# A graph layer on one core: 27 units and 22 GpSimd blocks instead of 24 and 25, with five units alone, another pacing of the ring, and 125-row DMAs split

**Profiler page.** How to read it: one execution, slowest core, us unless ns; L and a number is a source line. 1 busy time by engine, 2 the same in 40 slices (tenths; PEclk the granted TensorE clock), 3 DMA queues, 4 the chain that set the end, 5 groups by cost and what they waited for, 6 DMA issues and landing times.

```text
span 1616.5 us, 27433 instructions
## 1 busy us (share of the span) xinstructions
PE 1246.4 (77%) x9832; PEld 968.1 (60%) x9832; DVE 1014.1 (63%) x1881; ACT 639.3 (40%) x1305; POOL 772.2 (48%) x820
## 2 busy tenths in 40 slices
PE   0123161257989899899898998998999889989988
PEld 0111141145867677677676776776777667767767
DVE  3865232144776777677767776777677676867641
ACT  2723010032543354345433543454345434543443
POOL 0003433437655655565556555655564556555600
PEclk9756575578999999999999999999999999999999
DMA  4432111113233313331333133313331333123300
GB/s 140 142 132 73 30 58 47 30 30 112 55 91 100 104 43 93 99 105 45 93 100 106 42 92 99 105 46 92 100 106 42 93 99 100 49 90 103 92 22 11
DMA packets 75183, 129.73 MB, mean 80 GB/s; under 512 B 18652, under 2 KB 56922, under 8 KB 70730
## 3 DMA queue, kind: packets, MB, share of 16 engines
q1 hardware_dynamic: 48922, 73.35, 13.1%
q0 software_dynamic: 25856, 53.00, 13.0%
q10 hardware_dynamic: 274, 1.60, 0.4%
HBM read 114.78 MB, written 13.11 MB: 79 GB/s over the span
## 4 chain that ended last, share of the span: by engine, by line
PE 58%; DMA 26%; DVE 7%; issue 4%; POOL 3%; ACT 2%; another core or an unknown queue 0%; POOLq 0%; DVEq 0%; SPq 0%; ACTq 0%
PE banks L809 22%; PE banks L753 17%; DMA arena<-unit_codes 11%; DMA ring<-h_table,idx_all 8%; PE banks L674 6%; PE banks L823 5%; POOL ring L599 3%; DVE arena L1452 3%; PE banks L792 3%; DMA xin<-in_x_dram 3%; DMA unit_codes<-qlT 2%; DMA h_table<-xin 2%; PE banks L725 1%; PE banks L837 1%; PE banks L781 1%
## 5 line engine op out<-in xcount | busy, mean ns | idle before, releaser
L599 POOL DMA_INDIRECT ring<-h_table,idx_all x808 | 770.5, 954 | 763.6 <-PE banks L809 274.4
L1087 ACT CAST arena<-banks 128x512 f16<-128x512 f32 x600 | 334.8, 588 | 318.6 <-PE banks L753 312.7
L809 PE MATMUL banks<-dense,w 128*128 128x256 f32 (+1 forms) x1568 | 430.0, 393 | 23.4 <-DMA ring<-h_table,idx_all 23.2
L753 PE MATMUL banks<-xin,arena 125*128 125x256 f16 x2400 | 354.1, 286 | 113.6 <-DVE mean_rows L1491 95.1
L753 PEld LDWEIGHTS banks<-xin,arena 125*128 125x128 f16 x2400 | 234.4, 102 | 187.6 <-DVE mean_rows L1491 103.9
L809 PEld LDWEIGHTS banks<-dense,w 128*128 128x128 f32 x1568 | 272.0, 197 | 61.5 <-issue 24.2
L674 PE MATMUL banks<-ring,onehot 128*128 (+1 forms) x950 | 189.2, 294 | 98.0 <-issue 69.0
L1452 DVE TENSOR_SCALAR arena<-arena,code_ptr 128x768 f16<-128x768 f16 (+1 forms) x384 | 166.8, 486 | 152.7 <-DMA arena<-unit_codes 91.7
L674 PEld LDWEIGHTS banks<-ring,onehot 128*128 128x128 f16 x950 | 98.9, 104 | 159.8 <-issue 108.8
L1462 DVE TENSOR_TENSOR arena<-node,banks 128x768 f16<-128x768 f16 x192 | 176.3, 980 | 8.2 <-PE banks L770 8.2
L1066 ACT ACTIVATE dense<-banks,b2c 128x256 f32<-128x256 f32 (+1 forms) x196 | 93.9, 479 | 153.5 <-PE banks L809 153.5
(11 more groups left out here) (122 smaller groups left out, 943.3 us busy)
## 6 DMA issues: line engine op xcount, KB each, us to landing
arena<-unit_codes SPq DMA_DIRECT2D x24, 1600.0 KB, 8.3
ring<-h_table,idx_all POOLq DMA_INDIRECT x808, 2.5
xin<-in_x_dram SPq DMA_DIRECT2D x5, 1250.0 KB
h_table<-xin SPq DMA_DIRECT2D x5, 1250.0 KB
tblk<-h_table SPq DMA_DIRECT2D x48, 128.0 KB
xblk<-in_x_dram SPq DMA_DIRECT2D x48, 128.0 KB
out_dram<-dense SPq DMA_DIRECT2D x48, 128.0 KB
w<-in_L_gnn_W_dram SPq DMA_DIRECT2D x1, 1024.0 KB, 23.9
```

The costliest lines, as they stand in the source:

```text
L599: nc.gpsimd.indirect_dma_start(out=ring_tiles[:, t % RING, 0:2 * D], out_offset=None, in_=table, in_offset=bass.IndirectOffsetOnAxis(ap=id ...
L753: mm = nc.tensor.matmul(to, wide_l[0:TP, piece % WSLOTS, k, j, :], tab[0:TP, row_of(g, j), :], start=(j == 0), stop=(j == 1))
L809: mm = nc.tensor.matmul(l3_ps[c][:, 0:w], w2[:, q, c * P:(c + 1) * P], h2T[:, q, 0:w], start=(q == 0), stop=(q == HC - 1))
L1087: nc.scalar.copy(unit_msgs[:, 2 * pr:2 * pr + wide_of, 0:2 * D], unit_ps[pr % 2][:, 0:wide_of * 2 * D].rearrange("p (g d) -> p g d", d=2 * ...
```

**Old kernel.**

| what | value |
|---|---|
| time, median of 3 (lowest to highest) | 1621.32 us (1620.74 to 1627.52) |
| profiled execution: its own time / span of its trace | 1618.27 us / 1616.5 us |
| PE, DVE, ACT, POOL busy | 1246.4, 1014.1, 639.3, 772.2 us |
| gather of units, L753 PE MATMUL x2400 | 354.1 us busy |
| sum of units, L770 PE MATMUL x2400 | 149.5 us busy |
| segments of pool blocks, L674 PE MATMUL x950 | 189.2 us busy |
| layer 3, L809 PE MATMUL x1568 | 430.0 us busy |
| layers 2 and 4, L792 and L823 PE MATMUL x392 each | 109.5 and 102.4 us busy |
| ring gathers, L599 POOL x808 | 770.5 us busy |
| codes to HBM, L534: first and last start | 121.0 and 1527.0 us |
| codes back as broadcast, issue to landing, median of 24 | 8.3 us |
| share of the chain of waits: ring DMA, codes broadcast | 8%, 11% |
| mean busy share of the 16 DMA engines, 0 to 120 us | 0.41 |

**Task.**

```python
# x (12500, 128) f32; src, dst (200000,) int32, sorted by dst; H = 512
h = jnp.maximum(_layernorm(x), 0.0)
agg = segment_sum(h[src], dst, 12500)
deg = segment_sum(1, dst, 12500)
agg = agg / jnp.maximum(deg, 1.0)[:, None]
h1 = relu(agg @ Wg + h @ Ws + bg)          # 128 -> 128
h2 = tanh(h1 @ W1 + b1)                    # 128 -> 512
h3 = tanh(h2 @ W2 + b2)                    # 512 -> 512
out = x + h3 @ W3 + b3                     # 512 -> 128
```

**Patch.** There are 27 units and 22 pool blocks. Five periods (1, 2, 9, 15 and 21) hold a unit's dense layers alone; period 1 also sums the segments 0 and 1, and the first pool block's dense layers are in period 3. TensorE's opening is unit 0's gather, then the placing for unit 1 and the end of the period. A ring token is given by a helper that adds up an assumed time for each matmul and gives one when 3150 ns have passed and a pair of tiles is free; 12 pairs are open instead of 24, the wait for the landing before is gone, and pairs 6 to 11 wait for the codes of unit 0. VectorE finishes unit n before it matches the codes of unit n + 1, instead of after three of the first four matches. The loads of x and the stores of the table, 125 partitions each, are two DMAs of 112 and 13.

```diff
-EARLY_STEPS = 2
-DUO = 2
-OPEN_DUOS = 24
-PACED_DUOS = 52
+LOT = 2
+FIRST_LOTS = 6
+OPEN_LOTS = 12
+LOT_NS = 3150
-PB = 25
-PERIOD_STEPS = (2,) * 24
+PB = 22
+UNITS_ALONE = (1, 2, 9, 15, 21)
...
+    SPREAD = ((0, TP // 16 * 16), (TP // 16 * 16, TP))
...
+    PERIODS, ORDER = [((), [])], []
+    for n in range(1, UNITS):
+        pool = n - sum(alone <= n for alone in UNITS_ALONE)
+        if n == 1:
+            PERIODS.append(((0, 1), [PB]))
+        elif n in UNITS_ALONE:
+            PERIODS.append(((), [PB + n - 1]))
+        else:
+            PERIODS.append(((2 * pool, 2 * pool + 1), [pool - 1, PB + n - 1]))
...
             for c in range(TC):
-                sp.dma_start(xin[0:TP, c * ROWS:(c + 1) * ROWS], x_chunk[c]).then_inc(x_in[c], 16)
+                for lo, hi in SPREAD:
+                    sp.dma_start(xin[lo:hi, c * ROWS:(c + 1) * ROWS], x_chunk[c, lo:hi]).then_inc(x_in[c], 16)
...
-                sp.dma_start(t_chunk[c], tab[0:p, c * ROWS:c * ROWS + rows]
-                             ).then_inc(table_in[c % 2], 16)
+                for lo, hi in SPREAD:
+                    sp.dma_start(t_chunk[c, lo:hi], tab[lo:hi, c * ROWS:(c + 1) * ROWS]).then_inc(table_in[c % 2], 16)
...
-            for d in range(DUOS):
-                if 0 < d < PACED_DUOS:
-                    wait_for_landing(DUO * d - 1)
-                if d >= OPEN_DUOS:
-                    wait_alone(pool, duo_free, d - OPEN_DUOS + 1, issuing)
-                gather_duo(d)
+            for d in range(LOTS):
+                if d == FIRST_LOTS:
+                    pool.wait_ge(qlT_ready, 1)
+                elif d >= OPEN_LOTS:
+                    wait_alone(pool, lot_free, d - OPEN_LOTS + 1, issuing)
+                gather_lot(d)
...
+            def pace(mm, ns, tells=False):
+
+                lots["clock"] += ns
+                free = min(LOTS, lots["summed"] + LOTS_HELD) - lots["given"] - OPEN_LOTS
+                if lots["clock"] >= lots["due"] and free > 0 and not tells:
+                    lots["given"] += 1
+                    lots["due"] = max(lots["due"] + LOT_NS, lots["clock"] + LOT_NS * 3 // 4)
+                    mm.then_inc(lot_free, 1)
...
+            def end_period(n):
+
+                turn_codes(n + 1)
+                following = PERIODS[n + 1][1][0]
+                if is_unit(following):
+                    sum_unit(n, range(NP))
+                else:
+                    turn(PLACE[following])
+                    sum_unit(n, range(NP - 1))
+                    layer1(following, PLACE[following])
+                    sum_unit(n, [NP - 1])
+
+            def period_alone(n):
+
+                steps, (unit,) = PERIODS[n]
+                k = PLACE[unit]
+                if steps:
+                    segment(steps[0])
+                turn(k)
+                layer1(unit, k)
+                layer2(unit, k)
+                gather_pairs(n, range(2))
+
+                def beside_alone(slot):
+                    if slot == 9:
+                        carry_groups(n + 1)
+                    pr = 2 + sum(PAIRS_BETWEEN[:slot])
+                    gather_pairs(n, range(pr, pr + PAIRS_BETWEEN[slot]))
+
+                layer3(unit, k, beside_alone)
+                if steps:
+                    segment(steps[1])
+                place_chunk(n + 1, 0)
+                layer4(k)
+                place_chunk(n + 1, 1)
+                turn_out(k, n + 2)
+                end_period(n)
...
-            gather_pairs(0, range(PAIRS // 2 + 1), gives=(1, 5, 9))
+            gather_pairs(0, range(PAIRS // 2 + 1))
             carry_groups(1)
-            gather_pairs(0, range(PAIRS // 2 + 1, 21), gives=(16, 20))
-            segment(0, (3, 12))
-            gather_pairs(0, range(21, PAIRS), gives=(23,))
-            segment(1, (3, 12))
-            turn(0)
-            layer1(0, 0)
-            layer2(0, 0, gives=(0,))
...
-            sum_unit(0, range(NP - 2))
-            segment(2, (1, 3, 5, 7, 9, 11))
-            sum_unit(0, range(NP - 2, NP), gives=(NP - 2, NP - 1))
-            segment(3, (3, 7, 11, 15))
-            turn(1)
-            layer1(1, 1)
+            gather_pairs(0, range(PAIRS // 2 + 1, PAIRS))
+            for c in range(UCH):
+                place_chunk(1, c)
+            end_period(0)
             for n in range(1, UNITS):
-                period(n)
+                if n in UNITS_ALONE:
+                    period_alone(n)
+                else:
+                    period(n)
...
-                match_nodes(n, [2, 3])
-                match_nodes(n, [4, 5, 6, 7])
-                take_nodes(n + 1)
-                match_codes(n + 1, range(WSLOTS - 1))
-                finish_unit(n)
-                match_codes(n + 1, [WSLOTS - 1])
+                match_nodes(n, range(2, NP))
+                begin_unit(n + 1)
+
+            def begin_unit(n):
+
+                take_nodes(n)
+                finish_unit(n - 1)
+                match_codes(n, range(WSLOTS))
```

More of the change, by code:

```diff
@@ L88, in gnn_program @@
     GROUPS = 2 * STEPS + 1
-    DUOS = GROUPS * GT // DUO
-    DUOS_HELD = RING // DUO
-    STEP_DUOS = 2 * GT // DUO
+    LOTS = GROUPS * GT // LOT
+    LOTS_HELD = RING // LOT
+    STEP_LOTS = 2 * GT // LOT
     CHUNK = TP * ROWS
     TC = N // CHUNK
+    SPREAD = ((0, TP // 16 * 16), (TP // 16 * 16, TP))
     IC = -(-TILES // P)
@@ L108, in gnn_program @@
     UC = IC * P - UT0
-    assert D == P and UNITS == len(PERIOD_STEPS) and STEPS == EARLY_STEPS + sum(PERIOD_STEPS)
+    assert D == P and UNITS - 1 - len(UNITS_ALONE) == PB - 1 and UNITS_ALONE[0] == 1 and UNITS_ALONE[-1] < UNITS - 1
     assert TC * CHUNK == N and ODD and TC >= 4 and 2 * HI <= P and PIECES[-1][1] == HI and HI % 2 == 0 and ROWS % 2 == 0
@@ L121, in is_unit @@
         return m >= PB
[L123 to L128, removed]
+    PERIODS, ORDER = [((), [])], []
[7 more added lines that the diff above has]
+            PERIODS.append(((2 * pool, 2 * pool + 1), [pool - 1, PB + n - 1]))
+        ORDER += PERIODS[n][1]
     LAST_POOL, LAST_UNIT = len(ORDER), len(ORDER) + 1
@@ L358, in gnn_program @@
         seg_done = sem("seg_done")
-        duo_free = sem("duo_free")
+        lot_free = sem("lot_free")
         weight_ready = sem("weight_ready")
@@ L422, in table_whole @@
             for s in range(2):
-                eng.wait_ge(table_in[s], 16 * ((TC + 1 - s) // 2))
+                eng.wait_ge(table_in[s], 16 * len(SPREAD) * ((TC + 1 - s) // 2))
         def over_blocks(eng, step):
@@ L555, in _ @@
             spread_codes(1)
-            finish_block(0)
             for n, (_steps, blocks) in list(enumerate(PERIODS))[1:]:
-                finish_block(PLACE[blocks[0]])
+                if len(blocks) == 2:
+                    finish_block(PLACE[blocks[0]])
                 if n < UNITS - 1:
                     spread_codes(n + 1)
-                finish_block(PLACE[blocks[1]])
+                finish_block(PLACE[blocks[-1]])
             finish_block(LAST_POOL)
@@ L593, in _, with gather_lot @@
             pool.wait_ge(idx_turned, TB)
-            def gather_duo(d):
-                for t in range(DUO * d, DUO * (d + 1)):
+            def gather_lot(d):
+                for t in range(LOT * d, LOT * (d + 1)):
                     k = t // GT % RG
@@ L669, in begin_sums, with sum_tiles @@
                 return pe.value_load(lead_row[0:1, s:s + 1], min_val=0, max_val=REACH)
-            def sum_tiles(s, lead, tiles, gives=()):
+            def sum_tiles(s, lead, tiles):
                 for j in tiles:
@@ L676, in sum_tiles, with segment @@
                     if s:
-                        duos["summed"] = STEP_DUOS * (s - 1) + min(j + 1, 2 * GT) // DUO
+                        lots["summed"] = STEP_LOTS * (s - 1) + min(j + 1, 2 * GT) // LOT
+                    pace(mm, 114, j == W - 1)
                     if j == W - 1:
                         mm.then_inc(seg_done, 1)
[L680 to L685, removed]
+            def segment(s):
+                sum_tiles(s, begin_sums(s), range(W))
             def turn_own(slot):
@@ L712, in carry_groups @@
                 pe.wait_ge(group_count_ready, n + 1)
-                at(pe, oblk_ready, PLACE[PERIODS[n - 1][1][0]] if n else 0)
+                at(pe, oblk_ready, PLACE[PERIODS[n - 1][1][0]] if n > 1 else 0)
                 for t in range(TH // 2):
@@ L716, in carry_groups, with place_chunk @@
                 mm.then_inc(carry_done, 1)
-            def place_chunk(n, c, gives=False):
+            def place_chunk(n, c):
                 if c == 0:
@@ L727, in place_chunk @@
                                               start=(c == 0 and t == 0), stop=(c == UCH - 1 and t == CT - 1))
-                        if gives and t == 0 and h == 0:
-                            give_duo(mm)
+                        pace(mm, 45, t == CT - 1)
                 mm.then_inc(q_done, 1)
@@ L735, in turn_codes, with gather_pairs @@
```

(118 more changed lines are left out.)

33 lines of the change are left out of this document (5 added, 28 removed).

**After the run.** Faster: a run takes 12.5% less time than it did.

The changed kernel takes 1420.7 us (median of 10 runs, 1416.21 to 1426.73) against 1622.97 us for the kernel before on the same chip: a ratio of 0.8754, 95% interval 0.8729 to 0.8779. The profiled execution has a span of 1421.8 us. The forecast was 1455 us, with a range of 1415 to 1505: the measured time lies inside, near the lower end.

A forecast was written before the change was run, and what follows sets the result against it. It took transfers and ring tiles to bound the opening, and TensorE, with idle gaps at gather starts, to bind afterwards. 141 + 190 + 1026 + 88 = 1445 us, plus about 10, gave 1455 us, range 1415 to 1505.

The forecast's parts named there:

- The opening: Kernel start, until unit 1's codes leave: it fills with units, which need no ring; codes leave at about 141 us.
- The split loads: Loads in the opening: split, they should spread over more DMA engines and land some 25 us earlier; VectorE binds behind them.
- The paired period: Periods with pool block and unit: gather starts one match (1 us) behind the codes' landing; 51.3 us each, 20 take 1026.
- The lone units: Five periods with a unit alone: 38 us each, the paired 54.3 less some 16 for a pool block; 190 us together.
- The margin: Added to the sum of 1445 us: about 10 us for period 1's two segments and some ring waits.
- the rival: Ring with 12 open pairs: each of 44 segments could wait some 4.5 us, giving 1653 us; chance of slower 0.03.
- The end: The rest of the kernel behind the last codes: 88 us, as before.

**Why the prediction was right, and what it had missed.**

**The cause.** Three small parts of the change are enough for the fall from 1622.97 to 1420.7 us, and the rest of the change takes some of it back. Put into the kernel before one at a time, leaving out GpSimd's wait for each pair of ring tiles to land saved 112.3 us (1618.3 to 1506.0), finishing a unit before the next codes are matched saved 86.6 us (1531.8), and issuing 125-partition transfers as 112 and 13 saved 33.8 us (1584.5). The three together, with 24 units and 25 pool blocks left as they were, take 1381.8 us, 2.3% below the changed kernel. Of the three, only the order was also taken out of the changed kernel (1536.7 us).

**The opening: right in size, its reason not needed.** The prediction said that the opening fills because units need no ring, and that the codes for unit 1 leave at about 141 us. They left at 140.4 us. But the old opening, with its pool block and four early segments, fills nearly as well once the ring is no longer held back: with only the landing waits left out, the codes for unit 2 left at 271.6 us instead of 387.2, and with all three parts at 236.4 us. GpSimd had waited 128.2 us in 49 waits for its own transfers; handing tiles in freely raised the traffic from 77 to 103 GB/s. The prediction had read this wait from the trace (pairs gathered one after another) but gave the credit to the units. Whether units in the opening would have done as much with the landing waits left in was not tried.

**The split loads: under-read.** They were put at 25 us earlier. The ring began 35.8 us earlier with the split alone: the first load of x landed 13.8 us earlier, the last table store took 5.5 us instead of 25.6, and the kernel gained 33.8 us. The store shrank by so much because it had also stood behind earlier stores: while the last one was under way the DMA engines moved 129 GB/s, at which its 1.28 MB alone would take about 10 us (an estimate), and 234 GB/s after the split. The codes of unit 0, which do not need the ring, leave only some 18 us earlier (102.7 for 121.0 us), so in the changed kernel, whose opening runs on units, the split may be worth less than 33.8 us; it was not taken out there.

**The paired period: the term that was mis-sized.** A paired period does a pool block and a unit. It was put at 51.3 us and measured 50.0, over 20 periods 26 us and most of the distance between 1455 and 1420.7. The prediction counted only the earlier start of the gather, 3.0 us, and that part came true: TensorE's idle time in a paired period fell from 4.5 to 1.5 us. What it put at nothing is that TensorE's busy time fell too, from 49.8 to 48.4 us for the same matmuls. The trace of the kernel before shows why: TensorE idles for 4.3 us on average before a unit's gather, and behind 20 of its 22 such waits the granted clock over the first 4 us of the gather is 0.50 to 0.68 on average, that is 1.2 GHz of 2.4 for most or all of them; behind two it stays at 1.00. In one such period the first eight gather matmuls took 1.89 us, and 1.03 us after the change. With the order alone changed in the kernel before, the period fell from 54.3 to 50.4 us: 2.6 us of idle time and 1.2 us of busy time, at a mean clock of 0.99 instead of 0.96. Put back into the changed kernel, the old order cost 8% (1536.7 us). The Trainium skill (TensorE: Matmul & The Clock Gate, "Part 1: The HAM clock gate") describes the same two levels and says that activity releases the lower one; the trace agrees.

**The lone units: right in size by luck, and not asked to pay.** A period with a unit alone was put at 38 us and took 38.0 to 40.9, 39.6 on average. The 38 was the old paired period of 54.3 us less 16 for the pool block. Both are off, and the errors cancel: with the old order on VectorE put back into the changed kernel, a lone period takes 44.8 us and a paired one 53.4, so a pool block beside a unit was worth 8.6 us there and not 16; and the new order takes 5 us off the lone period, which the 38 left out. The prediction added five of them up and never asked what the same work would take otherwise. A paired period takes 50.0 us, so a pool block beside a unit adds only about 10.5 us, though TensorE is busy 13 us longer in it (48.4 of 50.0 us, against 35.1 of 38.9 in the three later lone periods): the lone unit leaves gaps that a pool block would fill. The chain of waits of the changed kernel in the period of unit 9 shows them:

```profile
533.16 0.35 DVE mean_rows L1501
...
533.55 0.45 PE banks L705 x2
...
534.03 0.61 ACT dense L1052
...
534.68 0.70 PE banks L781 x2
...
535.85 0.48 ACT dense L1062
...
536.37 3.42 PE banks L792 x8
```

The unit's mean, its turning, layer 1 and layer 2 follow one another with nothing of another block between, and layer 2's eight matmuls then run at a granted clock of 0.58 and take 602 ns each, where they take 386 ns in paired periods. Over that whole lone period the clock is 0.96, and 0.91 in the two later ones, where paired stretches have 0.99 to 1.00. Against the kernel with the three parts alone, the changed one gained 14.8 us in the opening and 1.4 at the end, and lost 59.1 us between (1116.4 us for 20 paired and 3 lone periods, against 1057.3 us for 21 paired ones). With 25 units, 24 pool blocks and one lone period the kernel takes 1369.3 us, 3.6% below the changed one and 1.3% below the one with the three parts alone. That run also had a token every 2700 ns in place of 3150. So the loss lies with the four further lone units, as far as the token spacing, which was changed with them, did not add to it; its paired periods take 49.8 us, 0.2 less than those of the changed kernel.

**The margin and the rival.** About 10 us had been added for two segments in a lone period and some ring waits; the changed kernel shows no ring wait of note (0.5 us at the segments), and the segments are inside the 198 us of the five lone periods, so this term made up for the 8 us by which those had been put too low. The end was 83.8 us where 88 had been put. The way to a slower kernel, segments that wait for the ring with 12 open pairs instead of 24, did not occur. Measured, the terms are 140 + 198 + 1000 + 84 = 1422 us, the span of the trace; the forecast terms were 141 + 190 + 1026 + 88 and 10.

**What stays open.** The even tokens were not tried alone. Paired periods take 50.4 us with the old tokens and the new order, and 50.0 or 49.8 with the new tokens, so they are worth about half a microsecond a period, if that is theirs. The new opening was not tried without the lone units that follow it, and neither the landing waits nor the unsplit DMAs were put back into the changed kernel.

**What to carry to other kernels.**

When a change has one large part and several small ones, put the small ones alone into the old kernel before the large one gets the credit: here they gave 236.5 us together, and the rest of the change gave 39 of them back. An idle gap of some 4 us on TensorE cost the gap here and, behind it in 20 of 22 cases, matmuls at the lower clock, so an order that lets a waiting engine do the other work first can be worth half as much again as the gap it closes. And the cost of a piece of work is what it adds to the stage that it joins, not its own length: beside a unit a pool block added 10.5 us, and a lone unit took 39.6.

**What the runs showed of the hardware that was not expected.**

- A wait of 5.0 us on TensorE was followed by 4.1 us at a granted clock of 0.50. Behind the 22 waits of 3.0 to 5.2 us before a gather in the kernel before, the clock of the next 4 us was below 0.7 in 20 and 1.00 in two. Over its 21 periods the mean was 0.96, and 0.99 with VectorE's order alone changed, where it fell behind 5 of 22 such waits. At 0.58 a 128x256 f32 matmul of layer 2 took 602 ns in place of 386.
- While stores of 125 partitions were under way the DMA engines were busy at a share of 0.30 and moved 129 GB/s; as 112 and 13 partitions it was 0.73 and 234 GB/s. The last store then took 5.5 us instead of 25.6, a part of which had been the queue of earlier stores.
- The DMA engines had room for more gathers at a time: GpSimd issued 38 tiles of 128 rows in 47.5 us without the landing waits and 20 with them, and the traffic rose from 77 to 103 GB/s.
- Gains of 112.3, 86.6 and 33.8 us, 232.6 in sum, came to 236.5 us together. The opening up to the codes for unit 2 became 115.6 us shorter by the landing waits, 36.4 by the split and 150.8 with all three; the period fell from 54.3 to 50.3 us, as with the order alone (50.4).
